# Five loads of 64 byte pieces ahead of the load of c on ScalarE's queue, in an adaLN transformer block on eight cores

### Which function is being tuned?

```python
mod = (silu(c) @ wmod).reshape(8, 6, 1, 512)          # c: 8 x 512, wmod: 512 x 3072
sa, ca, ga, sb, cb, gb = (mod[:, i] for i in range(6))
ga = (2 * (ga >= 0) - 1) * maximum(abs(ga), 0.25)     # the same for gb
h = layernorm(x) * (1 + ca) + sa                      # x: 8 x 512 x 512
x = x + ga * attention(h, w_qkv, w_o)                 # 16 heads of 128, softmax over 512 keys
h = layernorm(x) * (1 + cb) + sb
x = x + gb * ffn(h)                                   # silu(h Wg) * (h Wu), then Wd; 1408 hidden, integer weights
```

### What was edited?

ScalarE's queue issues five loads before that of `c`. The first reads 64 bytes of every 32nd row of x tiles 2 and 3 (8 pieces). Each of the other four reads 64 bytes of every 16th partition's row of one column load (8 pieces each). The pieces go to a new tile, `glance`, that nothing reads. ScalarE waits for all five before its stores of the output at the end.

```diff
+GLANCES = 8
...
+        glance = sb("glance", [P, KT * KT], f32)
...
-        d_c, d_scale = sem("d_c"), sem("d_scale")
+        d_c, d_scale, d_glance = sem("d_c"), sem("d_scale"), sem("d_glance")
...
         @block.scalar
         def _(act):
+            act.dma_start(glance[0:GLANCES, :], x_v[2:ST, ::P * 2 // GLANCES, 0:KT * KT]).then_inc(d_glance, 16)
+            for k in range(KT):
+                act.dma_start(glance[(k + 1) * GLANCES:(k + 2) * GLANCES, :],
+                              wmod_cols[k, ::P // GLANCES, 0, 0, 0:KT * KT]).then_inc(d_glance, 16)
             act.dma_start(cT[:, :], c).then_inc(d_c, 16)
             act.preload_act_table(ACT.Silu)
             act.wait_ge(d_c, 16)
...
+            act.wait_ge(d_glance, 16 * (KT + 1))
             for n in ACT_STORES:
                 store(act, n)
```

### Where does the old version spend its time?

One profiled execution on the slowest core, in us unless ns is written; L12 is line 12 of the kernel. 1 busy time (PEld: TensorE's weight loads), 2 busy tenths in 40 slices (PEclk: granted clock), 3 DMA queues, 4 the chain that ended last, 5 costly groups with the idle time before them and its releaser, 6 DMA issues.

```text
span 308.8 us, 4239 instructions; the slowest of 8 cores (307.8 to 308.8 us)
## 1 busy us (share of the span) xinstructions
PE 301.6 (98%) x1442; PEld 253.6 (82%) x1442; DVE 226.3 (73%) x406; ACT 186.9 (61%) x357; POOL 127.6 (41%) x112
## 2 busy tenths in 40 slices
PE   7999999999999999999999999999999999999994
PEld 7888888888888888888878888888887999888883
DVE  5788889788778878969888866759777858333344
ACT  5468567867758686675577695855881436353210
POOL 1153936889554554637185556544510210000000
PEclk9999999999999999999999999999999999999998
DMA  7994992287553961775444451500510009500003
GB/s 187 299 326 109 218 249 79 77 208 182 167 183 76 297 177 67 206 214 160 95 143 105 141 145 57 136 0 0 146 59 0 3 21 289 201 1 2 0 0 140
DMA packets 12727, 39.90 MB, mean 129 GB/s; under 512 B 1824, under 2 KB 2080, under 8 KB 12192
## 3 DMA queue, kind: packets, MB, share of 16 engines
q1 hardware_dynamic: 12272, 39.21, 44.9%
q10 hardware_dynamic: 432, 0.40, 0.4%
HBM read 38.55 MB, written 1.05 MB: 128 GB/s over the span
## 4 chain that ended last, share of the span: by engine, by line
PE 77%; issue 18%; DMA 3%; SPq 1%; DVE 0%; ACT 0%; POOL 0%; POOLq 0%
PE bank L1023 71%; DMA w_int<-wmod_cols 3%; PE bank L1039 1%; PE bank L1154 1%; PE bank L1101 1%; SPq L308 1%; PE bank L1163 0%; PE bank L1150 0%; ACT hF L549 0%; PE bank L1129 0%; PE bank L1104 0%; PE bank L1250 0%; POOL hT_hl L412 0%; PE bank L1134 0%; POOLq L80 0%
## 5 line engine op out<-in xcount | busy, mean ns | idle before, releaser
L1023 PE MATMUL bank<-hT_hl,w_hl 128*128 128x512 f32 (+1 forms) x676 | 153.1, 382 | 0.1
L1023 PEld LDWEIGHTS bank<-hT_hl,w_hl 128*128 128x128 f32 x676 | 123.5, 188 | 24.9 <-issue 0.4
L380 POOL TENSOR_TENSOR w_hl<-wqkv_raw,w_hl 128x512 fp32r<-128x512 f32 x48 | 61.8, 1300 | 31.5 <-ACT w_hl L471 28.7
L1023 PE MATMUL bank<-wo_hl,v_hl 128*128 128x512 f32 x208 | 50.5, 390 | 0.0
L502 ACT ACTIVATE bank<-bank,neg_max 128x512 f32<-128x512 f32 x62 | 40.7, 657 | 11.4 <-DVE neg_max L716 11.4
L1023 PE MATMUL bank<-k_hl,q_hl 128*128 128x512 f32 x192 | 46.1, 389 | 0.0
L1023 PEld LDWEIGHTS bank<-wo_hl,v_hl 128*128 128x128 f32 x208 | 38.9, 188 | 8.0
L716 DVE TENSOR_REDUCE neg_max<-bank 128x1 f32<-128x512 f32 x64 | 42.1, 688 | 0.8 <-PE bank L1023 0.6
L1023 PEld LDWEIGHTS bank<-k_hl,q_hl 128*128 128x128 f32 x192 | 36.0, 188 | 7.5
L401 POOL TENSOR_TENSOR wo_hl<-wo_raw,wo_hl 128x512 fp32r<-128x512 f32 x16 | 20.6, 1297 | 30.2 <-ACT wo_hl L485 30.2
L406 POOL TENSOR_TENSOR v_hl<-v_sum,v_hl 128x512 fp32r<-128x512 f32 x15 | 19.4, 1295 | 25.2 <-ACT v_hl L532 25.0
(11 more groups left out here) (140 smaller groups left out, 387.7 us busy)
## 6 DMA issues: line engine op xcount, KB each, us to landing
w_int<-wffn SPq DMA_DIRECT2D x15, 768.0 KB, 6.4
wqkv_raw<-wqkv SPq DMA_DIRECT2D x15, 512.0 KB, 5.5
wqkv_raw<-wqkv SPq DMA_DIRECT2D x18, 256.0 KB, 3.9
wo_raw<-wo SPq DMA_DIRECT2D x16, 256.0 KB, 2.9
wqkv_raw<-wffn SPq DMA_DIRECT2D x3, 768.0 KB, 5.3
w_int<-wmod_cols SPq DMA_DIRECT2D x4, 512.0 KB, 9.4
hF<-wmod_rows SPq DMA_DIRECT2D x4, 512.0 KB, 9.0
res<-x SPq DMA_DIRECT2D x4, 256.0 KB, 4.2
```

What stands on the lines that cost most here:

```text
L380: return pool.tensor_tensor(w_hl[:, h % 2, LO, cols], wqkv_raw[:, h % 2, a, :, :].rearrange("p k n -> p (k n)"), as_f32(w_hl[:, h % 2, HI, ...
L1023: ins = pe.matmul(out_, lhsT_hl(left), rhs_hl(right), start=start and n == 0, stop=stop and n == len(passes) - 1)
```

### How long did it take before?

| what | before |
|---|---|
| median of 3 runs | 310.67 us |
| the profiled execution | 310.77 us |
| its span, slowest core (core 5) | 308.8 us |
| spans of the eight cores | 307.8 to 308.8 us |
| TensorE busy | 301.6 us (98%) |
| ScalarE busy | 186.9 us (61%) |
| four x loads, issue to landing, core 5 (least, median, most) | 2.7, 4.2, 6.1 us |
| four column loads, median, core 5 | 9.4 us |
| the load of c, core 5 | 2.9 us |
| core 5, 2.25 to 3.00 us / 3.75 to 4.50 us | 330 GB/s / 38 GB/s |
| core 6, 2.25 to 3.00 us / 3.75 to 4.50 us | 250 GB/s / 117 GB/s |

### What was predicted before the run?

TensorE, dense from its first column products, bounds the kernel; core 5 stays near 308.8 us and core 6 reaches about 309.6 us in span, so the slowest core loses half a microsecond to one: 311.2 us, range 310.2 to 312.3 us.

### Faster or slower?

The kernel now needs 2.7% more time.

The changed kernel takes 319.59 us (median) against 310.88 us for the kernel before, measured again beside it. The ratio is 1.0267, 95% interval 1.0251 to 1.0283: 8.7 us slower, and far outside the forecast range of 310.2 to 312.3 us. (One run at 347.8 us and a lower clock on one die is left out of the ratio.) The profiled execution took 319.59 us; its slowest core, core 5, spans 317.7 us, and the others 313.4 to 317.1 us.

The account below looks back on a forecast made before the run.

Parts of the forecast that it names:

- TensorE's start sets the end: TensorE runs nearly gapless from the first column products (10.46 us in the slowest core), so the change is worth their shift.
- Five issues cost c about 2.05 us: ScalarE's queue: five issues at 0.41 us each ahead of c bring c about 2.05 us later; `cS` on core 5 5.72, not 3.67 us.
- The sum: ScalarE to TensorE, core 6: 4.10 + 2.05 + 2.74 + 1.52 + 0.52 = 10.93 us for the column products' start, against 9.85 us.
- No loss on core 5, 1.08 us on core 6: Start of column products: core 5 ready near 10.5 beside 10.46 us; core 6 at 10.93 against 9.85 us, 1.08 us lost.
- The reasoning on slack: Core 5 waits 0.68 us for the first column load, so later normalising, with transposes ending near 10.5 us, costs nothing.
- The pieces might end the dip in the load rate near 4 us: Loads: if first touch causes the dip, x tiles 2, 3 and columns land one to two us earlier; at most 0.68 us gained.
- The opposite outcome named in the prediction: Pieces also clear the dip for c and x tiles 0, 1; TensorE starts 0.68 us earlier, 310.0 us; faster by over 0.3%: 0.16.

### Why was the prediction wrong?

**The main cause.** The load of c is only 2 KB, but the transposes that TensorE starts with wait for it through ScalarE. The change issues it at 2.72 to 3.10 us instead of 0.74 us, by when SyncE's queue has issued all four x loads and begun the 512 KB column loads. It then takes 6.5 to 9.5 us to land instead of 2.9 to 3.5 us, and the kernel takes 319.59 instead of 310.88 us. What shows it: with c issued at 3.6 to 4.1 us, a little later than in the change, and no pieces at all, the kernel took 320.72 us (ratio 1.0280, 1.0236 to 1.0323; the change has 1.0267). With the pieces kept but c issued first, it took 311.43 us (0.9986, 0.9965 to 1.0006). No run issued c at just the time of the change with nothing ahead of it, so a small share of its place in the queue is not excluded.

**TensorE's start sets the end: right.** The prediction took the first column products as the point from which TensorE is dense. These are TensorE's products of the column loads with `cS`, ScalarE's silu of c. In the slowest core they start 7.47 us later, they and the transposes behind them run slower, and the span grows by 8.9 us.

**Five issues cost c about 2.05 us: right for the issue, wrong for the landing, and this is the step that failed.** The issue moved by 2.34 us in the slowest core. The sum moved `cS` by the same 2.05 us, and so kept the old 2.9 us of flight, as if it were a constant of a small load. It measured 9.5 us. So `cS` moved by 8.94 us, not 2.05, in the slowest core, and the term was too small by a factor of over four. The profile of the kernel before held a warning, though from loads of other sizes: the x loads (256 KB) landed in 2.7 to 6.1 us and the columns (512 KB), issued 2 us later, in a median of 9.4 us. For the 2 KB of c the time to landing depends on when it is issued.

The Trainium skill, page "DMA: Bandwidth & Descriptors", section "Queues, rings and completion order", says that SyncE's and ScalarE's queues share the same 16 DMA engines, and that a load's semaphore increment lands only after every earlier write from that engine, across its queues. The trace agrees that the two queues hinder each other: c took 9.5 us beside a median of 10.2 us for the column loads. But most of the wait is not one of the increments. With c issued late and nothing ahead of it, the slowest core shows the issue at 3.71 us, no packet of ScalarE's queue before 9.1 us, and 142 of 144 by 12.95 us, with `cS` at 13.48 us. In the kernel before all 144 had gone by 3.15 us, with `cS` at 3.67 us. So the pieces of c themselves come late, and the half microsecond behind them was there before. When they were through, 2.71 MB had moved on SyncE's queue, and 2.62 MB had been issued there ahead of c. In the changed kernel it was 2.42 MB by 11.65 us against 2.10 MB issued, in the kernel before 0.36 MB by 3.15 us against 0.26 MB (core 5 in both). That looks like c waiting its turn behind the bulk of the other queue. What makes it wait so stays open.

**No loss on core 5, 1.08 us on core 6: wrong with the same term.** (The span of core 6 was written as 309.6 us; 308.6 + 1.08 is 309.7, which changes nothing.) The column products of core 6 moved from 9.85 to 15.49 us, by 5.64 us. The reasoning on slack was sound: in the kernel before with two extra loads of ScalarE's function table, `cS` started at 4.62 us, up to 1.0 us late, and the kernel took 311.68 against 311.87 us. But slack of some 0.7 us is no help against 8.9.

**The clock was left out.** The prediction gave no price to a gap behind TensorE's warm-up, which ends near 9 us. After 7.67 us of idleness the mean granted clock was 0.54 from 16 to 23 us, where it had been 1.00. From the first transposes to the second group of column products TensorE took 6.56 instead of 3.76 us (4.44 less the wait of 0.68), 2.8 us more. With 100 warm-up transposes instead of 44 the clock stayed at 1.00 and the changed kernel took 317.15 us (1.0166, 1.0109 to 1.0224), 2.65 us less than the 319.8 us of a variant measured beside it, which is as slow as the change and has 44 warm-up transposes. The Trainium skill, page "TensorE: Matmul & The Clock Gate", Part 1, calls the throttled clock the default state, which activity releases. The trace agrees: on core 5 of the changed kernel, with TensorE idle from 8.5 to 16.2 us, the granted clock was 0.50 from 13 to 16 us, still 0.50 from 20 to 22 us with TensorE busy, and 1.00 again from 23 us on.

**The pieces might end the dip in the load rate near 4 us: no such gain.** With c first and the pieces behind it the ratio was 0.9986, its interval reaching over 1. The dip is not gone, it lies elsewhere: core 6 moved 19 GB/s from 4.50 to 5.25 us in the changed kernel and 30 GB/s with c first, where it had moved 240 GB/s before, with 117 GB/s from 3.75 to 4.50 us. The opposite outcome named in the prediction, that c comes hardly later and TensorE starts 0.68 us earlier, did not happen. Five loads that read one near place made the kernel as slow (319.8 us) as those that touch far ones.

**The sum as measured, slowest core.** `cS` starts 8.94 us later. ScalarE's normalising had waited for VectorE before, and that slack absorbs 0.8 us (it starts 15.25 − 7.13 = 8.12 us later). The wait for the end of the warm-up absorbs a little more, so the first transposes start 16.20 − 8.75 = 7.45 us later. The lower clock adds 2.8 us and core 5's earlier 0.68 us wait for the first column load is gone, so the second group of column products starts 22.76 − 13.19 = 9.57 us later. Some 0.7 us is regained by the end: 8.9 us.

### What carries over to other kernels?

A small load that gates a long chain belongs at the head of its queue and should be issued before any bulk traffic, that of other engines' queues too. Don't carry its time to landing over to another place: read it from loads issued at the moment to which it would move. Where TensorE is warmed up ahead of a wait, add the cost of the lower clock to any delay that outlasts the warm-up.

### What was unexpected of the hardware?

- How steeply a 2 KB load on a queue with nothing ahead of it depends on the time of its issue: 2.9 to 3.5 us when issued at 0.74 us, 8.3 to 9.8 us when issued at 3.6 to 4.1 us, with 2.6 MB of x and column loads issued by then on the other queue. Most of that time passes before its first piece moves. In the changed kernel the four cores that issued it at 2.72 us had it 6.5 to 8.2 us later, the four that issued it at 3.08 to 3.10 us 7.2 to 9.5 us later.
- ScalarE's table loads do not hold back a DMA issue that stands behind them in the program: with two of them ahead of it c was issued at 0.80 us, while the first ran from 0.74 to 2.02 us and the second began at 2.03 us.
- 40 further pieces of 64 bytes in five loads cost nothing that could be measured, as long as nothing that matters was issued behind them (0.9986).
